# A four-layer graph network on one core: record stores in tiles of 128 edges, in-degrees counted beside the stores, and three PSUM pair buffers in the first layer's pass

**Profile.** How to read it: one execution, slowest core, us unless ns; L and a number is a source line. 1 busy time by engine, 2 the same in 40 slices (tenths; PEclk the granted TensorE clock), 3 DMA queues, 4 the chain that set the end, 5 groups by cost and what they waited for, 6 DMA issues and landing times. The chain is left out here.

```text
span 10328.9 us, 87823 instructions
## 1 busy us (share of the span) xinstructions
PE 5240.0 (51%) x22876; PEld 3227.1 (31%) x22877; DVE 6135.8 (59%) x9015; ACT 2800.0 (27%) x6810; POOL 6144.2 (59%) x5710
## 2 busy tenths in 40 slices
PE   6000026465333327888888885733333777753333
PEld 3000025354222224444444442222222333332222
DVE  5000068333889878888888885455556999951111
ACT  0000000432000005666666664200001666630000
POOL 3777710000777746666666660177774777757775
PEclk9999999677555557787778776555556999976555
DMA  1000000688777751111111112755553333320001
GB/s 31 4 4 4 4 17 4 201 295 273 221 220 223 222 131 21 19 18 18 18 19 18 18 17 86 266 162 161 160 160 89 99 99 99 99 44 13 13 14 12
DMA packets 341278, 928.68 MB, mean 90 GB/s; under 512 B 156159, under 2 KB 191917, under 8 KB 328450
## 3 DMA queue, kind: packets, MB, share of 16 engines
q0 software_dynamic: 260608, 609.81, 23.8%
q1 hardware_dynamic: 80598, 318.17, 9.8%
HBM read 641.94 MB, written 284.76 MB: 90 GB/s over the span
## 5 line engine op out<-in xcount | busy, mean ns | idle before, releaser
L689 POOL DMA_INDIRECT work<-z_tab,idxz x1632 | 1869.1, 1145 | 2031.2 <-ACTq L680 1534.6
L642 PE MATMUL ps<-work 128*128 128x391 bf16 x11424 | 2161.7, 352 | 389.4 <-DVE work L561 222.0
L715 PE MATMUL ps<-work 128*64 128x125 f32 (+2 forms) x4896 | 1105.4, 415 | 2363.8 <-DVE work L954 1645.8
L715 PEld LDWEIGHTS ps<-work 128*64 128x64 f32 (+2 forms) x4896 | 860.6, 190 | 2609.6 <-issue 2525.5
L642 PEld LDWEIGHTS ps<-work 128*128 128x128 bf16 x11424 | 1170.0, 104 | 1435.7 <-issue 445.9
L603 ACT ACTIVATE work<-work 128x96 bf16<-128x96 bf16 x4488 | 1211.7, 360 | 118.1 <-DVE work L568 114.8
L538 POOL DMA_INDIRECT work<-zl_tab,idx x816 | 950.9, 1165 | 372.1 <-issue 263.1
L255 POOL DMA_INDIRECT rec_tab<-basis,idx x800 | 949.2, 1187 | 361.1 <-issue 243.5
L538 POOL DMA_INDIRECT work<-h_tab,idx x816 | 782.9, 959 | 636.9 <-DVE work L1337 294.2
L947 DVE TENSOR_TENSOR work<-work,basis 128x1024 f32<-128x1024 f32 x612 | 724.2, 1225 | 664.5 <-DMA work<-z_tab,idxz 664.2
L689 POOL DMA_INDIRECT work<-y_tab,idx x816 | 817.3, 1002 | 318.1 <-issue 248.4
(11 more groups left out here) (288 smaller groups left out, 6742.1 us busy)
## 6 DMA issues: line engine op xcount, KB each, us to landing
z_tab<-work SPq DMA_DIRECT2D x100, 1680.0 KB
z_tab<-work SPq DMA_DIRECT2D x100, 700.0 KB
work<-z_tab,idxz POOLq DMA_INDIRECT x1632, 4.0
work<-ew_tab SPq DMA_DIRECT2D x102, 256.0 KB
z_tab<-work SPq DMA_DIRECT2D x100, 195.0 KB
work<-h_tab,idx POOLq DMA_INDIRECT x816, 2.4
work<-t_tab,idx POOLq DMA_INDIRECT x816
work<-zl_tab,idx POOLq DMA_INDIRECT x816, 2.8
```

Source lines behind the costliest of these rows:

```text
L642: mm = pe.matmul(ps[:, 2 * u + h, 0:HW], w, ohr[:, x, k, h * HW:(h + 1) * HW], start=False, stop=False, skip_group_check=True)
L689: gp.indirect_dma_start(rows[:, x, k, :], None, table, bass.IndirectOffsetOnAxis(ap=idx[:, g * G + k:g * G + k + 1], axis=0)).then_inc(s[f ...
L715: mm = pe.matmul(flat[0:F, bass.ds(to[k], P)], out_of(x, k), local[:, x, k, :], start=False, stop=False, skip_group_check=True)
```

**Timings so far.**

- time, median of 3 runs: 10321.6 us (10298.51 to 10336.25)
- profiled execution: 10330.69 us, span 10328.9 us
- PE busy: 5240.0 us, 51%
- DVE busy: 6135.8 us, 59%
- ACT busy: 2800.0 us, 27%
- POOL busy: 6144.2 us, 59%
- indirect stores of records (L255): 800, from 162.8 to 1354.3 us
- pass of the first layer (L1278 first to last): 3886.5 to 6215.3 us

**Computes.**

```python
h = jnp.maximum(_layernorm(x, axis=-1), 0.0)
x = x + _L0_gnn_ref(h, edge_weight, edge_attr_3, edge_index, L0_gnn_w1, L0_gnn_b1, L0_gnn_w2, L0_gnn_b2)
h = jnp.maximum(_layernorm(x, axis=-1), 0.0)
x = x + _L1_gnn_ref(h, edge_index, edge_attr_3, L1_gnn_stn1_w, ...)
h = jnp.maximum(_layernorm(x, axis=-1), 0.0)
x = x + _L2_gnn_ref(h, edge_attr_2, L2_gnn_weight, L2_gnn_root_w, L2_gnn_root_b, edge_index)
h = jnp.maximum(_layernorm(x, axis=-1), 0.0)
x = x + _L3_gnn_ref(h, node_vec1, L3_gnn_W, L3_gnn_b, edge_index)

def _L0_gnn_ref(features, abs_distances, rel_vec, edge_index, w1, b1, w2, b2):
    src, dst = (edge_index[0], edge_index[1])
    R = jax.nn.relu(abs_distances[:, None] @ w1 + b1) @ w2 + b2      # 384 radial weights per edge
    Y = spherical_harmonics(rel_vec)
    Fj = features[src]
    ...
    msg = jnp.concatenate(msg_blocks, axis=-1)                       # products of R, Y and Fj, 32 per edge
    return jnp.zeros((features.shape[0], msg.shape[1])).at[dst].add(msg)

# the number of edges per dst node, used by _L2_gnn_ref:
degree = jnp.zeros((x.shape[0],), dtype=x.dtype).at[col].add(jnp.ones_like(col, dtype=x.dtype))
```

**Modification.** Records are stored in tiles of 128 edges: 781 full tiles and one of 32 instead of 800 of 125. The loads are laid out in rows of 128 edges (98 rows in each of 8 blocks), with the last, incomplete block filled before the loads. The ranking goes in 49 chunks of 16 tiles and hands out 7 pieces of stores instead of 40 chunks of 20 and 4 pieces. The edges per destination are no longer piled up in the first layer's pass: once the last piece of the places is worked out, VectorE makes the block one-hot and the place within the block of each dst, ScalarE makes one-hots of 125 from it, and TensorE sums 784 products of 125x25. In the pass the quarter one-hot is made for two of eight tiles instead of for all eight (ScalarE serves the other six), each tile has six scatter products instead of eight, and the banks 2 and 3 become a third pair buffer for the radial weights. The block after the pass no longer turns the counts.

```diff
 P = 125
 N = 3125
 E = 100000
-T = E // P
 EP = 128
+T = 784
+TFULL = E // EP
+TAIL = E % EP
 TE = 816
 REC = 9
 NT = N // P
@@ -36,8 +38,9 @@
 KN = 125
 KR = 100
 KH = 120
-LB = 100
+LB = 98
 NB = T // LB
+SIDE = 16
...
+                whole = (NB - 1) * LB
+                last = TFULL - whole
+
+                def load(stage, name, c, signal):
+                    flat_in = A[name] if c == 1 else A[name].rearrange("e c -> (e c)")
+                    sp.dma_start(stage[:, 0:NB - 1], flat_in[0:whole * EP * c].rearrange("(b r p) -> r b p", r=LB, p=EP * c)
+                                 ).then_inc(s[signal], 16)
+                    sp.dma_start(stage[0:last, NB - 1], flat_in[whole * EP * c:TFULL * EP * c].rearrange("(r p) -> r p", p=EP * c)
+                                 ).then_inc(s[signal], 16)
+                    sp.dma_start(stage[last:last + 1, NB - 1, 0:TAIL * c], flat_in[TFULL * EP * c:E * c].rearrange("(r p) -> r p", r=1)
+                                 ).then_inc(s[signal], 16)
+
+                sp.wait_ge(s["blank"], 5)
                 for k, a in enumerate(("src", "dst")):
-                    sp.dma_start(stage_i[:, k], A[a].rearrange("(b r p) -> r b p", r=LB, p=P)).then_inc(s["index"], 16)
-                sp.dma_start(stage3, A["edge_attr_3"].rearrange("(b r p) c -> r b (p c)", r=LB, p=P)).then_inc(s["load"], 16)
-                sp.dma_start(stage1, A["edge_weight"].rearrange("(b r p) -> r b p", r=LB, p=P)).then_inc(s["load"], 16)
-                sp.dma_start(stage2, A["edge_attr_2"].rearrange("(b r p) c -> r b (p c)", r=LB, p=P)).then_inc(s["load"], 16)
+                    load(stage_i[:, k], a, 1, "index")
+                load(stage3, "edge_attr_3", 3, "load")
+                load(stage1, "edge_weight", 1, "load")
+                load(stage2, "edge_attr_2", 2, "load")
...
+                for stage, blank in ((stage_i[:, 0], -1), (stage_i[:, 1], -1), (stage3, 0), (stage1, 0), (stage2, 0)):
+                    v.memset(stage[:, NB - 1], blank).then_inc(s["blank"], 1)
...
-            PIECES = 4
-            CHUNKS = T // 20
+                                                "ranked", "read", "product", "index", "moved0", "moved1", "dst", "squared", "local_d", "taken")}
+            PIECES = 7
+            CHUNKS = T // SIDE
...
-                    for t in range(piece * T // PIECES, (piece + 1) * T // PIECES):
+                    for t in range(piece * T // PIECES, min((piece + 1) * T // PIECES, TFULL + 1)):
+                        rows = EP if t < TFULL else TAIL
                         moved = s[f"moved{t // 16 % 2}"]
                         if t >= 32 and t % 16 == 0:
                             gp.wait_ge(moved, 256 * (t // 32))
-                        gp.indirect_dma_start(rec_tab, bass.IndirectOffsetOnAxis(ap=idx1s[0:P, t:t + 1], axis=0), rec[:, t, :], None
+                        gp.indirect_dma_start(rec_tab, bass.IndirectOffsetOnAxis(ap=idx1s[0:rows, t:t + 1], axis=0), rec[0:rows, t, :], None
...
-                    out_ = ps[0:P, 4 + c % 4, 0:20 * NT]
-                    pe.matmul(out_, tri[0:P, 0:P], onehot[:, 20 * c:20 * c + 20, :].rearrange("p t b -> p (t b)"), start=True, stop=False,
+                    out_ = ps[:, 4 + c % 4, 0:SIDE * NT]
+                    pe.matmul(out_, tri, onehot[:, SIDE * c:SIDE * c + SIDE, :].rearrange("p t b -> p (t b)"), start=True, stop=False,
                               skip_group_check=True)
-                    pe.matmul(out_, bc(ident[0:40, c:c + 1], [40, P]), base40, start=False, stop=True, skip_group_check=True
+                    pe.matmul(out_, bc(ident[0:CHUNKS, c:c + 1], [CHUNKS, EP]), base_rows, start=False, stop=True, skip_group_check=True
                               ).then_inc(s["ranked"], 1)
+                for c in range(CHUNKS):
+                    pe.wait_ge(s["local_d"], c + 1)
+                    for k in range(SIDE):
+                        t = SIDE * c + k
+                        mm = pe.matmul(ps[0:P, 3, 0:NT], local_d[:, c % 2, k, :], onehot[:, t, :], start=t == 0, stop=t == T - 1,
+                                       skip_group_check=True)
+                    mm.then_inc(s["taken"], 1)
+
+            @block.scalar
+            def _(a):
+                dst_local = idxz[:, 0:T].bitcast(F32)
+                a.wait_ge(s["dst"], 1)
+                for c in range(CHUNKS):
+                    x = c % 2
+                    if c >= 2:
+                        a.wait_ge(s["taken"], c - 1)
+                    for k in range(SIDE):
+                        t = SIDE * c + k
+                        o = a.activation(square_d[:, x, k, :], iota_n[:, :], ACT.Square, bias=dst_local[:, t:t + 1], scale=-1.0)
+                    o.then_inc(s["squared"], 1)
+                    a.wait_ge(s["squared"], c + 1)
+                    a.activation(local_d[:, x], square_d[:, x], ACT.Relu, bias=1.0, scale=-1.0).then_inc(s["local_d"], 1)
...
+                dst_local = idxz[:, 0:T].bitcast(F32)
+                v.wait_ge(s["stored_offsets"], 16)
+                v.wait_ge(s["index"], PIECES)
+                done(v.memset(reached[:, :, NT:NT + 1], 0.0))
+                done(v.tensor_tensor(reached[:, :, 0:NT], bc(rec[:, :, 2:3], [EP, T, NT]), bc(steps[:, None, :], [EP, T, NT]), ALU.is_ge))
+                done(v.tensor_tensor(onehot, reached[:, :, 0:NT], reached[:, :, 1:NT + 1], ALU.subtract))
+                done(v.tensor_reduce(dst_local, reached[:, :, 0:NT], AX.X, ALU.add))
+                done(v.tensor_scalar(dst_local, dst_local, -float(P), float(P), ALU.mult, ALU.add))
+                v.tensor_tensor(dst_local, rec[:, :, 2], dst_local, ALU.add).then_inc(s["dst"], 1)
+                v.wait_ge(s["taken"], CHUNKS)
+                v.tensor_copy(deg_d[:, :], ps[0:P, 3, 0:NT])
...
-            GQ = G if extra == "ones" else GV
-            ohq = carve(EP, [2, GQ, 128], BF16)
+            ohq = carve(EP, [2, GV, 128], BF16)
             ohr = carve(EP, [2, G, QW], BF16)
             square = carve(EP, [QW], BF16)
             quad4 = carve(EP, [2, G, 4])
-            nacc = U + (1 if extra else 0)
...
-                        v.tensor_tensor(by_quad(ohq[:, x, 0:GQ]), bc(quads[:, None], [EP, GQ, 4, C]), bc(quad[:, bass.ds(g * G, GQ)][:, :, None, None],
-                                        [EP, GQ, 4, C]), ALU.is_equal).then_inc(s[f"quads{x}"], 1)
+                        v.tensor_tensor(by_quad(ohq[:, x]), bc(quads[:, None], [EP, GV, 4, C]), bc(quad[:, bass.ds(g * G, GV)][:, :, None, None],
+                                        [EP, GV, 4, C]), ALU.is_equal).then_inc(s[f"quads{x}"], 1)
...
-                            if extra == "ones":
-                                jobs.append((U, ohq[:, x, k, :]))
...
-                    pe.wait_ge(s[f"radial_used{pair % 2}"], (2 * i + x) * (G // 4) + (pair // 2 + 1))
+                    b = pair % 3
+                    pe.wait_ge(s[f"radial_used{b}"], (2 * i + x) * (2 if b == 0 else 1) + (pair // 3 + 1))
                     for k in (2 * pair, 2 * pair + 1):
-                        mm = pe.matmul(ps[0:EP, 4 + k % 4, 0:384], hid[:, x, k * EP:(k + 1) * EP], w2mix, start=True, stop=True,
+                        mm = pe.matmul(ps[0:EP, 2 + 2 * b + k % 2, 0:384], hid[:, x, k * EP:(k + 1) * EP], w2mix, start=True, stop=True,
                                        skip_group_check=True)
                     mm.then_inc(s[f"radial{x}"], 1)
...
-                    bank = 4 + 2 * (pair % 2)
+                    bank = 2 + 2 * (pair % 3)
...
-                    o.then_inc(s[f"radial_used{pair % 2}"], 1)
-                for half in range(2):
-                    v.wait_ge(s[f"radial_used{half}"], g * (G // 4) + (G // 4 + 1))
+                    o.then_inc(s[f"radial_used{pair % 3}"], 1)
+                for b in range(3):
+                    v.wait_ge(s[f"radial_used{b}"], g * (2 if b == 0 else 1) + (3 if b == 0 else 2))
...
-                pe.wait_ge(s["deg"], 1)
-                turn_to_nodes(pe, degT, 6).then_inc(s["turned"], 1)
...
-                unit_to_rows(lambda o, i: v.tensor_copy(o, i), 2, degT, 0).then_inc(s["deg"], 1)
+                v.wait_ge(s["turned"], 1)
+                v.tensor_tensor(X[:, :, :], X[:, :, :], nodes_of(4), ALU.add).then_inc(s["turned"], 1)
                 v.wait_ge(s["turned"], 2)
-                v.tensor_copy(deg_d[:, :], nodes_of(6)[:, :, 0])
-                v.tensor_tensor(X[:, :, :], X[:, :, :], nodes_of(4), ALU.add).then_inc(s["turned"], 1)
-                v.wait_ge(s["turned"], 3)
                 vec_norm(v)
```

More of the change, by code:

```diff
@@ L131, in build @@
         at[0] = 0
-        stage_i = carve(LB, [2, NB, P], I32)
+        stage_i = carve(LB, [2, NB, EP], I32)
         iota_i = carve(EP, [QW], I32)
         quads_i = carve(EP, [4, C], I32)
[L135 to L138, removed]
+        stage_f = carve(LB, [2, NB, EP])
+        stage3 = carve(LB, [NB, EP * 3])
+        stage2 = carve(LB, [NB, EP * 2])
+        stage1 = carve(LB, [NB, EP])
```

(57 more changed lines are left out.)

21 lines of the change are left out of this document (10 added, 11 removed).

**Effect.** Change in run time: -4.2%.

| | before | after |
|---|---|---|
| time, median | 10321.6 us | 9882.6 us (9879.6 to 9883.9) |
| ratio | | 0.9576, 95% interval 0.9558 to 0.9594 |
| span of the profiled execution | 10328.9 us | 9878.1 us |
| ranking, to the first record store | 162.8 us | 142.7 us |
| record stores, first to last start | 1191.5 us | 1024.5 us |

The stretches run from one marker to the next, so they add up (with 61 us behind the last gather in both): 20.1 + 167.0 - 7.8 + 6.5 + 247.6 + 4.4 - 6.0 + 19.1 - 0.1 = 450.8 us, the difference of the two spans. Two stretches hold 92% of the 450.8 us: the stores and the first layer's pass.

The account below looks back on a forecast made before the run. The prediction took GpSimd's record stores and VectorE in the first layer's pass as the bounds. Savings of 213 + 10 + 240 + 8 = 471 us gave 9850 us, range 9770 to 10060; with the store's price unchanged, 10036 us.

Parts of the forecast that it names:

- 213 us at the stores: Record stores on GpSimd: 782 stores at 0.95 us each take 981 us instead of 1194 us, 213 us less.
- 10 us ahead of them: Ranking before the stores: a first piece of seven chunks of 16 tiles starts the first store perhaps 10 us earlier.
- 240 us in the first layer's pass: First layer's pass: third buffer and shorter quarter one-hot save 2.6 us a group, 260 us in all, taken as 240 us.
- 8 us in the block after it: Block after the first layer's pass: some 8 us less.
- VectorE for the bound: First layer's pass: VectorE, busy 20.3 us of 22.9 us per group, sets the time.
- the products taken from TensorE: First layer's pass: TensorE loses 16 products of 0.2 us a group and stays below VectorE; no saving counted.
- the odd row count: Record stores: 125 rows being odd is why they cost 1.187 us against 0.944 us for gathers of 128; 65%.
- the direction: Record stores: the other possible reason for their higher price, that they are stores and not gathers; held less likely.
- the counting hides under the stores: Beside the record stores: counting on VectorE, ScalarE and TensorE, idle there, adds no time.
- The way to a slower kernel: First layer's pass: TensorE granted 0.5 instead of 0.79, 408 us more; 10685 us with unchanged store prices; slower 0.02.

**Why the prediction was right, and where its terms were off.**

The prediction was 9850 us (9770 to 10060) from four savings: 213 us at the stores, 10 us ahead of them, 240 us in the first layer's pass, and 8 us in the block after it. The kernel took 9882.6 us, 439.0 us less than before instead of 471.

**The main cause is the first layer's pass: 247.6 of the 450.8 us between the spans.** The prediction held VectorE for the bound there, and that VectorE waits for radial weights 1.8 us in each of the 102 groups, which a third pair buffer would remove. That held: in the changed kernel the wait is 19.5 us in 89 groups, where it was 154.3 us in 87. With two pairs put back into the changed kernel alone, the pass grew by 195.5 us and the wait came back, 135.3 us in 72 groups. With the long quarter one-hot and the two products a tile put back alone it grew by 111.7 us. With both put back it was 2328.4 us against 2328.8 us before the change.

The size came out close (240 us), in part by luck: the prediction's own sum was 2.6 us a group, 260 us in all, and it took 240 us without a reason for the discount; the pass gained 2.4 us a group. A piece of the argument was thin as well: the products taken from TensorE were counted for nothing, as TensorE had less to do than VectorE. Putting one-hot and products back cost 1.1 us a group, of which the longer one-hot is 0.8 us (1213 ns instead of 415 ns); the other 0.3 us is VectorE's wait, 0.52 us a group instead of 0.22 us. Nor do the two savings simply add: from the old pass, the third pair alone gives 135.5 us and the rest alone 51.7 us, together 247.2 us. One likely reason is TensorE's clock. With two pairs and fewer products TensorE's radial product has a median of 844 ns at a granted clock of 0.76, where the old pass had 591 ns at 0.80 and the changed one 487 ns at 0.83; so the wait with two pairs even rose, from 1.74 to 1.89 us a group. With three pairs the same step lowered the wait from 0.52 to 0.22 us a group. The two together are 0.45 us a group, 46 us of the 60 us that both savings give beyond their sum. That the clock is behind it was not tried by itself.

**The second cause is the price of a record store.** The argument was that gathers of 128 rows cost 0.944 us and stores of 125 rows 1.187 us, and that the odd row count (65%) is the reason rather than the direction. The row count it was, though not because 125 is odd. With 781 stores of the changed kernel writing 125 of their 128 rows, a store took 1187 ns again and the stretch grew by 170.5 us. Stores of 127, 126, 124 and 120 rows took 2536, 974, 1307 and 983 ns, so the price does not follow from the count being odd or the tile not full, and it falls as the largest divisor up to 16 grows, with 13, 14 and 15 within 9 ns of each other. The Trainium skill, DMA: Bandwidth & Descriptors, in the section on why a DMA increments its semaphore by 16, states that a DMA is spread over the largest number of engines up to 16 that divides the slowest dimension of both its sides; for these row counts that would be 1 for 127, 4 for 124, 5 for 125, 14 for 126, 15 for 120 and 16 for 128. The order of the measured prices agrees with that rule; the number of engines itself is read off no trace here.

**The term that was mis-sized is the stores: 167.0 us instead of 213 us.** Its parts, by the trace: 18 stores fewer at 1.492 us each (1.187 us and 0.305 us between two), 27 us; 781 stores cheaper by 0.229 us, 179 us; less 30 us because two stores stood still for 20.87 and 10.91 us, and less 8 us because the last six of the seven pieces begin with a gap of 1.7 us instead of 0.3 us. Sum: 168 us. Against the 213 us the 30 us and the 8 us are most of what is missing; another 6 us are the price of 0.958 us where 0.95 us was taken. The gaps' cause stays open: with 125 rows a store they were 0.3 us again, with the same seven pieces. The failed step is the sentence that the counting hides under the stores. ScalarE's and TensorE's part of it does: from 300 us on, with both at work until 610 us, no store took more than 971 ns. VectorE's does not: its two tensor_tensor instructions over 19600 elements (20.58 and 11.18 us) kept GpSimd's stores waiting, and without the count the stretch of the stores was 30.1 us shorter. The Trainium skill, SBUF — State Buffer, in the section on SBUF's two separate sides, states that a VectorE instruction with two SBUF inputs locks a port pair that a GpSimd instruction needs that reads SBUF, for its whole length. By that rule, the trace agrees: the two instructions with two inputs stopped the stores, and the reduce with one input (20.57 us) did not.

**Ahead of the stores** 20.1 us were saved, not 10, which had been called an estimate. The ranking's first compare starts at 42.1 us instead of 49.3 us, 7 us earlier, behind the changed loads; and the first piece of places is ready 14.5 us after the first chunk is read (142.2 less 127.7 us), not 25.5 us (162.1 less 136.6 us), 11 us earlier, since it holds seven chunks of 16 tiles and not ten of 20.

**The block after the pass** was to give 8 us. From the last scatter product to the last turn of the features it takes 21.9 us (5832.0 to 5853.9 us) instead of 26.9 us (6263.7 to 6290.6 us), 5 us.

**The way to a slower kernel** was that TensorE, with less work, is granted the lower clock and becomes the bound. That did not come: the granted clock in the pass was 0.82 against 0.79 before. With three pairs TensorE makes its radial products in one go rather than in small waits on VectorE: there it waits for VectorE only 1.8 us in 89 groups at its weight loads, where it waited 313.6 us in 87.

**What the prediction did not have** is the 19.1 us of the last pass, whose code is not changed. Its 816 gathers took 798.2 us instead of 817.3 us, all of it. But that is not shown to come from the change. In the six kernels with a part put back, left out or altered, which all have the same last pass, it took 1057.9 to 1065.4 us four times, as before the change, and 1045.0 and 1042.8 us twice, as after it; one of these two has the whole first-layer pass of before. The four ran on one chip and the two on another, and on these two chips the kernel before had medians of 10329.2 and 10310.1 us, 19.2 us apart. So the difference may be one of chips rather than of kernels; what makes it stays open.

**What to carry to other kernels.**

Where two engines hand work to each other in PSUM, count the waits of the engine that bounds the stage before the work of the other: a third buffer removed 1.7 us of waiting a group here (with two 1.89 us, with three 0.22 us), and once the hand-over was loose, work taken from the bound engine was worth its full length. Choose the rows of an indirect store by their divisors, 16 first of all, and not by how near they are to 128: a store of 128 rows cost 0.96 us to issue, one of 125 rows 1.19 us and one of 127 rows 2.54 us, and this kernel issues nearly 800. And work moved beside GpSimd's stores was free here on ScalarE and TensorE, but each of two long VectorE instructions with two inputs held a store up for about as long as it ran.

**What the runs showed of the hardware.**

- The price of issuing one indirect store of 36-byte records, median by rows: 64 rows 897 ns, 96 rows 909, 112 rows 932, 128 rows 958, 126 rows 974, 104 and 120 rows 983, 125 rows 1178 to 1187, 124 rows 1307, 127 rows 2536. Within the multiples of 16 it falls slowly with the rows.
- A GpSimd store stood 20.87 us beside a VectorE tensor_tensor of 20.58 us and 10.91 us beside one of 11.18 us, and took 0.96 us beside a reduce of 20.57 us.
- TensorE's granted clock in the pass (4100 to 5700 us) followed neither its work nor its busy time alone: 0.80 with two pairs and eight scatter products a tile (TensorE busy for 89% of the stretch), 0.76 with two pairs and six (80%), 0.90 with three pairs and eight (84%), and 0.83 with three pairs and six (75%).
- A clock row needs a duration beside it. While the ranks are made the profile grants 1.00 before (125 to 240 us) and 0.50 after (115 to 230 us), yet the product for the ranks took much the same for each column, 677 ns for 500 columns (1.35 ns each) before and 515 ns for 400 (1.29 ns each) after (groups by line, of before and after):

```profile
L289 PE MATMUL ps<-work 125*125 125x500 bf16 x13 | 8.8, 677 | 9.7 <-DMA work<-base_tab 9.7
```

```profile
L312 PE MATMUL ps<-work 128*128 128x400 bf16 x49 | 25.2, 515 | 10.2 <-DMA work<-base_tab 10.2
```
